# Splitting the weighing of values for one strip of each pair, with exponentials written over the scores

## Chip, cores and metric

One core of a Trainium2 chip runs the whole program. The metric is the device time of one execution in microseconds (us); the times below are of the kernel before, three runs and one profiled execution.

## What is computed

An image batch of 8 images with 128 channels and 56x56 pixels goes through neighbourhood attention (16 heads of 8 channels, a 7x7 window around each pixel) and then through a mixture of eight experts, two of which each pixel takes. The part of the reference that the change touches is the weighted sum of values:

```python
attn = jax.nn.softmax(logits, axis=-1)        # 49 neighbours of each pixel and head
out = jnp.zeros_like(q)
t = 0
for a in range(KSZ):
    va = jnp.take(v, si + a, axis=2)
    for c in range(KSZ):
        vac = jnp.take(va, sj + c, axis=3)
        out = out + attn[..., t, None] * vac
        t += 1
x = x + (out @ proj_w.T + proj_b)             # then a layer norm, the router and the experts
```

## The kernel before

**Two stages.** The attention of all images comes first (until about 2200 us), with the routing of finished pixels beside it; the experts and the final sum follow. The change lies in the first stage alone.

**Tiles.** An image has 14 strips of 4 rows. Two strips make a pair, 7 pairs an image, 56 pairs in all. A strip has 14 tiles of 4x4 pixels; two tiles are a unit, so a pair has 14 units, numbered m = 0 to 13: units 0 to 6 are its first strip (st = 0), units 7 to 13 its second (st = 1). A tile attends to a 10x10 window of keys.

**A unit's way.** TensorE makes the scores (`scores`, L511: 12 matmuls, three 16-bit products for each of four 128x100 blocks, into one of two PSUM banks). VectorE adds the bias and takes the maximum (`add_bias`, L678). ScalarE takes exponentials (`exps`, L1061), TensorE transposes the four blocks (`transposes`, L520), ScalarE copies them to `pt` (`t_evict`, L1069). TensorE weighs: four 32-bit matmuls with `pt` as stationary operand (100 keys x 128 queries) and 65 columns of `vwin` moving (`weigh`, L533). VectorE divides and picks each head's own columns (`sums`, `own_head`, `pick`, L690 to L708), GpSimd splits off the low part (`split_l`, L962), and once per strip TensorE folds the heads (`fold_heads`, L546) and projects (`proj`, L492).

**Order.** Every engine runs the same loop: a pair J, and in it steps m = 0 to 13. At step m TensorE takes the scores of unit m, the transposes of unit m-3 (L_T), and the weighing of unit m-4 (L_V); VectorE picks unit m-5 (L_P), GpSimd splits unit m-6 (L_H). Negative numbers are units of the pair before. FOLD, EVICT and PROJECT follow from L_F. Between these stand the steps of the layer norm and of q, k and v for pair I = J+3 (`A_STEPS`: mean L454 at step 1, variance L459 at 3, q L475 at 9, k L479 at 10, v L485 at 12) and of the router for pair J-2 (`R_STEPS`). Each engine is strictly in this order; semaphores tie the engines together. The loop's code is unrolled over eight pairs, and the loop goes back five times.

**Buffers.** `ps_s`, `ps_t`, `ps_av` and `pt` have two slots each (m % 2), `sc` and `pr` four. So the scores of unit m wait for the maximum of unit m-2, and the copy to `pt` waits for the weighing of the unit two before.

**The sync engine's queue.** SyncE (SP) issues nearly all transfers, in order. Its body for pair J is

```python
store_x1(J - 1, 0); load_x(I + 1)
windows(J, 1, ...)          # 12 transfers, waits av_done: pair J-1 wholly weighed
spread_q(J + 1, 1 - par)    # 16 transfers held<-qring, needed by scores of pair J+1, unit 0
store_x1(J - 1, 1); load_res(J, 0)
windows(J + 1, 0, ...)      # 12 transfers, waits av_done: first strip of J wholly weighed
load_res(J, 1); load_tokens(J - 1, ...); store_v(I)
```

`windows` fetches the 10x10 windows of values of a strip into `vwin` (L343, L346) from the DRAM tensor `v_pix`; it waits until the same half of `vwin` has been read out by the pair before. `spread_q` lays out q of the next pair in `held` (L331), and TensorE waits for it (`q_exp`) ahead of unit 0. `store_v` (L321) writes the values of pair I to `v_pix`.

## Time and profile before

| | us |
|---|---|
| median of three runs (lowest, highest) | 3026.8 (3026.31, 3032.82) |
| the profiled execution's own time | 3022.68 |
| its span, first to last instruction | 3020.9 |

The profile lists, for each engine, how long it was busy, which wait ended its idle time, and rows in order of time. PE is TensorE's matmuls, PEld its weight loads, DVE VectorE, ACT ScalarE, POOL GpSimd, SP (SPq in rows on transfers) SyncE. On TensorE a row's duration runs past the start of the next row, because matmuls are pipelined; what a group costs is read from start to start.

### The profile page before, as it was taken

The page shows a single profiled execution, that of the slowest core. Times are in us where ns is not written, and L with a number is a line of the kernel's source. Part 1 is how long each engine was busy: PE and PEld are TensorE (multiplying, and loading weights), DVE is VectorE, ACT ScalarE, POOL GpSimd, SP SyncE. Part 2 cuts the span into 40 slices and gives each one's busy share as a digit, 9 for nine tenths or more (in the row PEclk, how much of TensorE's full clock was granted, in tenths as well). Part 3 has the DMA queues.
Part 4 walks back from the last instruction along what each step waited for, and adds up shares of the span by engine and source line. Part 5 has one row for each costly group of instructions (what it writes and reads, how often), then busy time and mean ns, then how long its engine had stood idle before and what let it go on. Part 6 is the DMA issues. An engine that isn't in the chain of part 4 may idle for free. (4 is left out here: it accounts for less than half of the span.)

```text
span 3020.9 us, 112796 instructions
## 1 busy us (share of the span) xinstructions
PE 2688.8 (89%) x31346; PEld 2395.9 (79%) x31451; DVE 2269.4 (75%) x12559; ACT 2114.3 (70%) x5724; POOL 1583.9 (52%) x2025
## 2 busy tenths in 40 slices
PE   4789999999999999999999999999939999999733
PEld 2789999899989998999899989999936766776522
DVE  2668888788878887888788868888857888888655
ACT  1567878787878886887787868888847777777500
POOL 2135555455545554555455545555565777777600
PEclk9999999999999999999999999999969999999855
DMA  2665666555546664656566645566645444444399
GB/s 48 153 122 124 129 124 123 112 122 127 126 102 130 124 124 102 130 128 124 101 127 128 129 99 124 125 125 129 132 91 105 97 94 97 97 94 97 101 323 322
DMA packets 714047, 378.50 MB, mean 125 GB/s; under 512 B 422528, under 2 KB 669984, under 8 KB 713504
## 3 DMA queue, kind: packets, MB, share of 16 engines
q1 hardware_dynamic: 660704, 235.97, 40.3%
q10 hardware_dynamic: 24192, 81.67, 9.5%
q0 software_dynamic: 28608, 54.48, 6.1%
q8 instruction: 235, 3.85, 0.6%
q14 instruction: 308, 2.52, 0.3%
HBM read 233.43 MB, written 98.11 MB: 110 GB/s over the span
## 5 line engine op out<-in xcount | busy, mean ns | idle before, releaser
L1061 ACT ACTIVATE pr<-sc,nmx 128x100 f32<-128x100 f32 x3136 | 923.9, 369 | 61.9 <-DVE nmx L678 60.9
L962 POOL TENSOR_TENSOR oml<-om 128x256 f16<-128x256 f32 x784 | 479.6, 612 | 907.3 <-DVE om L708 890.4
L533 PE MATMUL bank<-vwin,pt 100*128 100x65 f32 x6272 | 806.2, 272 | 36.3 <-DVE om L708 28.1
L678 DVE CUSTOM_DVE_ANT_0 sc<-bank,near 128x100 f32<-128x100 f32 x3136 | 633.5, 257 | 253.7 <-PE bank L511 207.8
L533 PEld LDWEIGHTS bank<-vwin,pt 100*128 100x128 f32 x6272 | 773.4, 194 | 54.3 <-ACT pt L1069 39.5
L511 PE MATMUL bank<-kimg,held 128*128 (+2 forms) x9408 | 628.2, 216 | 40.9 <-issue 22.9
L511 PEld LDWEIGHTS bank<-kimg,held 128*128 128x128 bf16 (+1 forms) x9408 | 561.3, 100 | 88.3 <-issue 56.7
L1069 ACT ACTIVATE pt<-bank 100x512 f32<-100x512 f32 x784 | 460.6, 587 | 223.5 <-PE bank L520 208.8
L1367 POOL DMA_INDIRECT yrows<-ye,meta x420 | 449.2, 1070 | 154.6 <-issue 109.8
L930 POOL DMA_INDIRECT xrows<-rows,idx x448 | 433.9, 969 | 114.9 <-issue 75.5
L520 PE MATMUL bank<-cst_sb,pr 128*100 128x128 f32 x3136 | 477.1, 275 | 0.0
L1385 ACT ACTIVATE hf<-bank,b_sb 128x512 f32<-128x512 f32 x420 | 294.3, 701 | 167.5 <-PE bank L1263 167.5
L708 DVE TENSOR_TENSOR om<-bank,orec 128x128 f32<-128x128 f32 x1568 | 382.3, 285 | 32.0
L1314 DVE TENSOR_TENSOR hl<-hf,hh 128x512 bf16<-128x512 f32 x420 | 290.4, 692 | 103.1 <-ACT hh L1385 92.7
L1263 PE MATMUL bank<-xT,held 128*128 128x512 bf16 x1156 | 268.1, 381 | 70.8 <-DMA xT<-xrows 42.2
L520 PEld LDWEIGHTS bank<-cst_sb,pr 128*100 128x100 f32 x3136 | 316.3, 129 | 0.2
L1277 PE MATMUL bank<-held,hh 128*128 x3360 | 292.6, 219 | 0.0
L1277 PE MATMUL bank<-held,hl 128*128 x1680 | 286.8, 219 | 0.0
L1277 PEld LDWEIGHTS bank<-held,hh 128*128 128x128 bf16 x3360 | 262.6, 98 | 24.6 <-issue 0.3
L1263 PEld LDWEIGHTS bank<-xT,held 128*128 x1260 | 115.4, 98 | 190.3 <-issue 65.1
L678 DVE DVE_READ_ACCUMULATOR2_ANT nmx<- 128x1 f32 x3136 | 258.5, 82 | 2.8 <-issue 0.5
L1385 ACT ACTIVATE hh<-bank,b_sb 128x512 bf16<-128x512 f32 x315 | 219.4, 697 | 0.0
(133 smaller groups left out, 3366.8 us busy)
## 6 DMA issues: line engine op xcount, KB each, us to landing
vwin<-v_pix SPq DMA_DIRECT2D x1120, 60.5 KB
near<-bias_rows ACTq DMA_DIRECT2D x112, 600.0 KB, 4.7
y<-yrows SPq DMA_DIRECT2D x112, 224.0 KB, 4.3
held<-qring SPq DMA_DIRECT2D x896, 14.0 KB
v_pix<-vrow SPq DMA_DIRECT2D x56, 225.8 KB
xin<-in_x SPq DMA_DIRECT2D x56, 224.0 KB
xres<-in_x SPq DMA_DIRECT2D x112, 112.0 KB
x<-xres SPq DMA_DIRECT2D x112, 112.0 KB
```

Of the source, the lines that this page charges most:

```text
L511: mm = pe.matmul(ps_s[m % 2][:, 2 * t + blk, :], a_, b_, start=n == 0, stop=n == 2)
L520: mm = pe.transpose(ps_t[m % 2][0:NKEY, k * 128:(k + 1) * 128], pr[:, ring(m, par), k, :], ident)
L533: mm = pe.matmul(ps_av[m % 2][:, 2 * t + blk, :], pt[:, m % 2, 2 * t + blk, :], vwin[:, st, 2 * u + t, 64 * blk:64 * blk + 65], start=True ...
L678: i = v.tensor_tensor_reduce(out=sc[:, ring(m, par), k, :], in0=ps_s[m % 2][:, k, :], in1=near[:, st, ct, k, :], scale=-1.0, scalar=-MASKE ...
L930: g.indirect_dma_start(out=xrows, out_offset=bass.IndirectOffsetOnAxis(ap=idx[:, par, j, n:n + 1], axis=0), in_=rowsi[:, par, j, n, :], in ...
L962: g.tensor_tensor(oml[:, st, u], om[:, st, u], om_h[:, st, u], ALU.subtract).then_inc(s["oml_done"], 1)
L1061: i = a.activation(pr[:, r, k, :], sc[:, r, k, :], ACT.Exp, bias=nmx[:, r, k:k + 1], scale=-1.0)
L1069: i = a.activation(pt[:, m % 2].rearrange("p a q -> p (a q)"), ps_t[m % 2][0:NKEY, :], ACT.Copy)
L1263: mm = pe.matmul(ps_h[f][:, :], a_[:, w], xT[:, r % XR, part, :], start=n == 0, stop=n == 2)
L1277: mm = pe.matmul(o[:, g * C:(g + 1) * C], a_[:, slot, tok], b_[:, w], start=f == 0 and g == 0 and n == 0, stop=f == FC - 1 and g == 3 and ...
L1367: g.indirect_dma_start(out=yrows, out_offset=bass.IndirectOffsetOnAxis(ap=meta[:, r, q, 1:2].bitcast(U32), axis=0), in_=ye[:, r % XR, q, : ...
L1385: j = a.activation(h[:, slot], ps_h[f][:, :], ACT.Relu, bias=b1_sb[:, bass.ds(e * FC + f, 1)])
```

## The change

The first strip of each pair is weighed with split numbers. The exponentials' transpose stays 32-bit in `pt`; its upper 16 bits, read in place, are the high part (`pt_h`, bf16), and GpSimd subtracts them to make a 16-bit low part `pl` (`split_t`, 100x512 elements, once per unit of the first strip). The values are stored a second time, as a bf16 high and an fp16 low part side by side (`vcut`, DRAM tensor `v_cut`), and the first strip's windows are fetched from there. Each of the four 32-bit matmuls of a unit becomes three 16-bit ones. The second strip is weighed as before. The weighing, and what follows it, is put one step later (L_V, L_P, L_H, L_F each +1). ScalarE writes the exponentials over the scores, so `pr` goes, and `add_bias` waits for the transposes of the unit four before instead of its exponentials. ScalarE evicts v twice, VectorE makes its low part (`a_v_l`, step 12), and the 4-element product `true_gap` moves from VectorE to GpSimd. GpSimd's scatters of routed rows move to steps 0 to 3 and 10 to 13.

```diff
-L_T, L_V, L_P, L_H, L_F = 3, 4, 5, 6, 7
+L_T, L_V, L_P, L_H, L_F = 3, 5, 6, 7, 8
-V_DMAS = 16
+V_DMAS = 32
...
+        vwin_h = vwin[:, 0].bitcast(BF16)[:, :, 0:VW]
+        vwin_l = vwin[:, 0].bitcast(FP16)[:, :, VW:2 * VW]
+        pl = asb("pl", [NKEY, 2, 4, 128], FP16)
+        pt_h = pt[:].bitcast(BF16)[:, :, :, 1::2]
...
                     sp.dma_start(dst, vrow[:]).then_inc(s["v_store"], 16)
+                    dst = bass.AP(v_cut.tensor, I * (PAIR * VW), [[VW, HALF], [HALF * VW, NROW], [1, VW]])
+                    sp.dma_start(dst, vcut[:]).then_inc(s["v_store"], 16)
...
-                        src = bass.AP(v_pix.tensor, at + (kr * W + 1) * VW, [[VW, KW], [TS * VW, NTILE - 2], [1, VW]])
+                        src = bass.AP((v_cut if st == 0 else v_pix).tensor, at + (kr * W + 1) * VW, [[VW, KW], [TS * VW, NTILE - 2], [1, VW]])
...
-                    pe.wait_ge(s["th_done"], n + 1)
+                    if st == 0:
+                        pe.wait_ge(s["t_out"], UNITS * J + u + 1)
+                    else:
+                        pe.wait_ge(s["th_done"], n + 1)
...
+                            if st == 0:
+                                p_h, p_l = pt_h[:, m % 2, 2 * t + blk, :], pl[:, m % 2, 2 * t + blk, :]
+                                v_h, v_l = vwin_h[:, 2 * u + t, cols], vwin_l[:, 2 * u + t, cols]
+                                for k, (a_, b_) in enumerate(((p_h, v_h), (p_h, v_l), (p_l, v_h))):
+                                    mm = pe.matmul(at_, a_, b_, start=k == 0, stop=k == 2)
...
+                def a_v_l(I):
+                    v.wait_ge(s["v_h"], I + 1)
+                    for blk in range(2):
+                        cols = slice(65 * blk, 65 * blk + 64)
+                        i = v.tensor_tensor(vcut_l[:, :, cols],
+                                            ps_a[0:HALF, :].rearrange("p (n c) -> p n c", n=NROW)[:, :, 64 * blk:64 * blk + 64],
+                                            vcut_h[:, :, cols], ALU.subtract)
+                    i.then_inc(s["v_out"], 1)
...
-                        v.wait_ge(s["exp_done"], n - RING + 1)
+                        v.wait_ge(s["t_done"], n - RING + 1)
...
-                SCATTERS = {0: (0, 0), 2: (0, 1), 3: (0, 2), 5: (0, 3), 6: (1, 0), 9: (1, 1), 10: (1, 2), 12: (1, 3)}
+                SCATTERS = {0: (0, 0), 1: (0, 1), 2: (0, 2), 3: (0, 3), 10: (1, 0), 11: (1, 1), 12: (1, 2), 13: (1, 3)}
...
+                def split_t(J, m, par):
+                    n = UPP * J + m
+                    g.wait_ge(s["th_done"], n + 1)
+                    g.tensor_tensor(pl[:, m % 2], pt[:, m % 2], pt_h[:, m % 2], ALU.subtract).then_inc(s["t_out"], 1)
...
+                            if L_T <= m < L_T + UNITS:
+                                split_t(*back(J, m, par, L_T))
...
                     for blk in range(2):
-                        i = a.activation(vrow[:, :, 65 * blk:65 * blk + 64],
-                                         ps_a[0:HALF, :].rearrange("p (n c) -> p n c", n=NROW)[:, :, 64 * blk:64 * blk + 64],
-                                         ACT.Copy)
-                    i.then_inc(s["v_out"], 1)
+                        for to in (vrow, vcut_h):
+                            i = a.activation(to[:, :, 65 * blk:65 * blk + 64],
+                                             ps_a[0:HALF, :].rearrange("p (n c) -> p n c", n=NROW)[:, :, 64 * blk:64 * blk + 64],
+                                             ACT.Copy)
+                    i.then_inc(s["v_h"], 1)
...
-                            i = a.activation(pr[:, r, k, :], sc[:, r, k, :], ACT.Exp, bias=nmx[:, r, k:k + 1], scale=-1.0)
+                            i = a.activation(sc[:, r, k, :], sc[:, r, k, :], ACT.Exp, bias=nmx[:, r, k:k + 1], scale=-1.0)
```

On TensorE, steps 3, 4 and the start of step 5 of a pair stood like this (L511 scores, L520 transposes, L533 weighing; L459 is the variance, L557 the router's transpose). The weighings are those of units 13 of the pair before, 0 and 1:

```order
L511 MATMUL bank<-kimg,held 128x100 x12
L520 MATMUL bank<-cst_sb,pr 100x128 x4
L533 MATMUL bank<-vwin,pt 128x65 x4
L459 MATMUL bank<-cst_sb,sq 112x1 x4
L511 MATMUL bank<-kimg,held 128x100 x12
L520 MATMUL bank<-cst_sb,pr 100x128 x4
L533 MATMUL bank<-vwin,pt 128x65 x4
L557 MATMUL bank<-cst_sb,xt 112x128 x4
L511 MATMUL bank<-kimg,held 128x100 x12
L520 MATMUL bank<-cst_sb,pr 100x128 x4
L533 MATMUL bank<-vwin,pt 128x65 x4
```

Now (L520 scores, L529 transposes, L552 32-bit weighing, L550 split weighing, L468 variance, L575 the router's transpose) the same steps weigh units 12 and 13 of the pair before and then unit 0:

```order
L520 MATMUL bank<-kimg,held 128x100 x12
L529 MATMUL bank<-cst_sb,sc 100x128 x4
L552 MATMUL bank<-vwin,pt 128x65 x4
L468 MATMUL bank<-cst_sb,sq 112x1 x4
L520 MATMUL bank<-kimg,held 128x100 x12
L529 MATMUL bank<-cst_sb,sc 100x128 x4
L552 MATMUL bank<-vwin,pt 128x65 x4
L575 MATMUL bank<-cst_sb,xt 112x128 x4
L520 MATMUL bank<-kimg,held 128x100 x12
L529 MATMUL bank<-cst_sb,sc 100x128 x4
L550 MATMUL bank<-vwin,pt 128x65 x2
L550 MATMUL bank<-vwin,pl 128x65
```

The last weighing of the pair before has moved from step 3 to step 4, and the split weighings fill steps 5 to 11. The folds (L546, now L564) have moved from the ends of steps 6 and 13 to the ends of steps 7 and 0 in the same way.

On SP, from the end of one pair's body to the first transfer of `windows(J, 1)`, before (L365 tokens, L321 values, L358 x1 store, L314 input):

```order
L365 DMA xt<-x 128x448 [waits r_logit]
L321 ISA [waits v_out]
L321 DMA v_pix<-vrow 112x4x129
L357 ISA
L358 ISA [waits proj_out]
L358 DMA x<-xres 128x224
L313 REGISTER_ALU
L314 ISA [waits xc_done]
L314 DMA xin<-in_x 128x448
L343 ISA [waits av_done,v_store]
L343 ISA
L343 DMA vwin<-v_pix 10x12x129
```

And now:

```order
L374 DMA xt<-x 128x448 [waits r_logit]
L328 ISA [waits v_out]
L328 DMA v_pix<-vrow 112x4x129
L330 DMA v_cut<-vcut 112x4x129
L366 ISA
L367 ISA [waits proj_out]
L367 DMA x<-xres 128x224
L320 REGISTER_ALU
L321 ISA [waits xc_done]
L321 DMA xin<-in_x 128x448
L352 ISA [waits av_done,v_store]
L352 ISA
```

One transfer of the same size has come in behind the store of the values; everything else of SP's order is as it was.

## Rows read from the trace of the kernel before

**Rows 1.** The page: span, busy time, slices of the span.

```profile
span 3020.9 us, 112796 instructions
PE 2688.8 (89%) x31346; PEld 2395.9 (79%) x31451; DVE 2269.4 (75%) x12559; ACT 2114.3 (70%) x5724; POOL 1583.9 (52%) x2025
PE   4789999999999999999999999999939999999733
```

**Rows 2.** Windows: busy us of each engine (count), clock, DMA share, GB/s.

```profile
1480.00:1517.00 37.00, 36.12 (x446) 34.01 (x443) 30.16 (x208) 29.46 (x89) 19.69 (x29) 1.00 0.62 120
```

**Rows 3.** Timeline of PE: start, us, engine, line, operation, [idle before <-releaser].

```profile
1505.14 1.00 PE L533 MATMUL bank<-vwin,pt 100*128 100x65 f32 x8
...
1506.66 0.17 PE L546 MATMUL bank<-fold_b,oml 128*128 128x16 bf16 x1
1506.90 0.91 PE L511 MATMUL bank<-kimg,held 128*128 x12
...
1508.09 1.00 PE L533 MATMUL bank<-vwin,pt 100*128 100x65 f32 x8
1508.93 0.80 PE L511 MATMUL bank<-kimg,held 128*128 x12
1509.56 0.60 PE L520 MATMUL bank<-cst_sb,pr 128*100 128x128 f32 x4
...
1515.05 1.08 PE L533 MATMUL bank<-vwin,pt 100*128 100x65 f32 x8
...
1517.79 1.00 PE L533 MATMUL bank<-vwin,pt 100*128 100x65 f32 x8
...
1539.51 1.08 PE L533 MATMUL bank<-vwin,pt 100*128 100x65 f32 x8 [0.63 <-DVE om L708]
...
1542.37 1.00 PE L533 MATMUL bank<-vwin,pt 100*128 100x65 f32 x8
1544.12 0.84 PE L511 MATMUL bank<-kimg,held 128*128 x12
```

**Rows 4.** Timeline of SP: start, us, line, transfer, count.

```profile
1512.01 1.44 SPq L321 DMA_DIRECT2D v_pix<-vrow  x1
...
1516.61 4.62 SPq L343 DMA_DIRECT2D vwin<-v_pix  x10
1521.40 1.83 SPq L346 DMA_DIRECT2D vwin<-v_pix  x2
1523.49 13.89 SPq L331 DMA_DIRECT2D held<-qring  x16
1537.67 0.39 SPq L358 DMA_DIRECT2D x<-xres  x1
```

**Rows 5.** The same timeline one pair later.

```profile
1548.42 0.52 SPq L321 DMA_DIRECT2D v_pix<-vrow  x1
```

**Rows 6.** SP's waits, 500 to 2000 us: total us, times, longest.

```profile
SPq L339 <- PE bank L533: 60.3, 34, 2.1
SPq L358 <- DVE xres L718: 53.3, 30, 5.7
SPq L343 <- PE bank L533: 11.8, 5, 3.1
```

**Rows 7.** Transfers by line: count, KB each, median us to landing.

```profile
gath<-pad_rows POOLq DMA_DIRECT2D x16, 18.8 KB, 2.0
```

**Rows 8.** Groups by form: busy us, mean ns, idle before, releaser.

```profile
L962 POOL TENSOR_TENSOR oml<-om 128x256 f16<-128x256 f32 x784 | 479.6, 612 | 907.3 <-DVE om L708 890.4 <-issue 10.1
L935 POOL TENSOR_TENSOR rows<-xnf,rows 112x512 bf16<-112x512 f32 x56 | 65.2, 1164 | 0.1
L1033 ACT ACTIVATE vrow<-bank 112x256 f32<-112x256 f32 x112 | 36.9, 382 | 68.1 <-PE bank L485 68.1
L656 DVE TENSOR_TENSOR qring<-bank,qring 128x224 f32 x96 | 34.3, 400 | 20.4 <-ACT qring L1017 13.7 <-issue 6.7
```

**Rows 9.** Windows where the loop goes back: columns as in Rows 2.

```profile
1461.00:1465.50 4.50, 0.31 (x13) 0.21 (x9) 0.46 (x3) 1.57 (x6) 1.03 (x4) 0.94 0.86 101
1465.50:1475.00 9.50, 9.49 (x55) 8.36 (x56) 3.80 (x25) 3.64 (x9) 2.90 (x4) 0.50 0.57 145
```

More of the change, by code:

```diff
@@ L225, in build @@
         names = """w_in w_scaled w1_in cst_in rpb_in pad_out gath_in turned win_in bias_done zeroed pad_zero
-            x_in mean_done xc_done sq_done sub_done th_done oml_done
+            x_in mean_done xc_done sq_done v_h sub_done th_done oml_done
             var_done ve_done root_done spread_done xn_done q_done q_h q_out k_done k_h k_out v_done v_out v_store q_exp0 q_exp1
-            v_in0 v_in1 s_done max_done exp_done t_done av_done rec_done orec_done om_done
+            v_in0 v_in1 s_done max_done exp_done t_done t_out av_done rec_done orec_done om_done
             o_done o_out proj_done proj_out bias_out near_in0 near_in1 xres_in0 xres_in1 x1_store0 x1_store1
@@ L341, in windows @@
                     for kr in range(KW):
-                        src = bass.AP(v_pix.tensor, at + (kr * W + 1) * VW, [[VW, KW], [TS * VW, NTILE - 2], [1, VW]])
+                        src = bass.AP((v_cut if st == 0 else v_pix).tensor, at + (kr * W + 1) * VW, [[VW, KW], [TS * VW, NTILE - 2], [1, VW]])
                         sp.dma_start(vwin[kr * KW:(kr + 1) * KW, st, 1:NTILE - 1], src).then_inc(s[f"v_in{st}"], 16)
                     for t, c0 in ((0, 0), (NTILE - 1, W - KW)):
-                        src = bass.AP(v_pix.tensor, at + c0 * VW, [[W * VW, KW], [VW, KW], [1, VW]])
+                        src = bass.AP((v_cut if st == 0 else v_pix).tensor, at + c0 * VW, [[W * VW, KW], [VW, KW], [1, VW]])
                         sp.dma_start(vwin[:, st, t], src).then_inc(s[f"v_in{st}"], 16)
@@ L532, in weigh @@
                         for blk in range(2):
-                            mm = pe.matmul(ps_av[m % 2][:, 2 * t + blk, :], pt[:, m % 2, 2 * t + blk, :],
-                                           vwin[:, st, 2 * u + t, 64 * blk:64 * blk + 65], start=True, stop=True)
+                            at_, cols = ps_av[m % 2][:, 2 * t + blk, :], slice(64 * blk, 64 * blk + 65)
+                            if st == 0:
[3 more added lines that the diff above has]
+                                    mm = pe.matmul(at_, a_, b_, start=k == 0, stop=k == 2)
+                            else:
+                                mm = pe.matmul(at_, pt[:, m % 2, 2 * t + blk, :], vwin[:, st, 2 * u + t, cols], start=True, stop=True)
                     mm.then_inc(s["av_done"], 1)
@@ L622, in _ @@
                 v.memset(qexp[:, 1].rearrange("p s t h q -> p (s t h q)"), 0.0).then_inc(s["zeroed"], 1)
+                v.memset(vcut_l[:, :, 64:65], 0.0)
+                v.memset(vcut_h[:, :, 64:65], 1.0)
                 v.memset(vrow[:, :, 64:65], 1.0).then_inc(s["pad_zero"], 1)
@@ L743, in rank @@
                     i.then_inc(s["r_top"], 1)
+                    if not early(c, 1):
+                        v.wait_ge(s["r_gapr"], c)
                     v.tensor_tensor(gap[:], top[:, :, 1], top[:, :, 0], ALU.subtract).then_inc(s["r_gap"], 1)
@@ L754, in pick_two @@
                     v.tensor_tensor(hots[:, par], hot[:, par, 0], hot[:, par, 1], ALU.add).then_inc(s["r_hots"], 1)
-                def true_gap(c, par):
-                    v.wait_ge(s["r_pow"], c + 1)
-                    v.wait_ge(s["r_gap"], c + 1)
-                    v.tensor_tensor(gapr[:], gap[:], rs[:, par], ALU.mult).then_inc(s["r_gapr"], 1)
                 def places(c, par):
@@ L780, in shares @@
                                     ALU.mult).then_inc(s["r_gate"], 1)
-                R_STEPS = {5: (moments,), 6: (spreads, choose), 7: (rank,), 9: (pick_two,), 11: (true_gap, places), 13: (shares,)}
+                R_STEPS = {5: (moments,), 6: (spreads, choose), 7: (rank,), 9: (pick_two,), 11: (places,), 13: (shares,)}
                 def bias_tables():
@@ L823, in body @@
                             LATE_STEPS[m](I)
-                LATE_STEPS = {9: a_q_l, 10: a_k_l}
+                LATE_STEPS = {9: a_q_l, 10: a_k_l, 12: a_v_l}
                 A_STEPS = {1: a_center, 3: a_guess, 8: a_norm}
@@ L918, in root @@
                     g.tensor_tensor(nmr[:, par], nm[:], rs[:, par], ALU.mult).then_inc(s["r_nmr"], 1)
+                    g.wait_ge(s["r_gap"], c + 1)
+                    if not early(c, 1):
+                        g.wait_ge(s["r_eg"], 2 * c)
+                    g.tensor_tensor(gapr[:], gap[:], rs[:, par], ALU.mult).then_inc(s["r_gapr"], 1)
                 def scatter(c, par, j, n):
@@ L1057, in exps @@
                     if subtracted(m):
-                        i = a.activation(pr[:, r], sc[:, r], ACT.Exp)
+                        i = a.activation(sc[:, r], sc[:, r], ACT.Exp)
                     else:
                         for k in range(4):
-                            i = a.activation(pr[:, r, k, :], sc[:, r, k, :], ACT.Exp, bias=nmx[:, r, k:k + 1], scale=-1.0)
+                            i = a.activation(sc[:, r, k, :], sc[:, r, k, :], ACT.Exp, bias=nmx[:, r, k:k + 1], scale=-1.0)
                     i.then_inc(s["exp_done"], 1)
```

9 lines of the change are left out of this document (6 added, 3 removed).

## The prediction

> **What bounds the kernel now.** I read the page first. TensorE is busy 89% of the span and its slices stand at 9 from the fourth to the thirtieth of 40, which is the attention [rows 1]; the slices behind belong to the experts, which the change leaves alone. So the question is what one pair takes. The timeline of PE gives it: unit 0's scores start at 1506.90 and those of the next pair at 1544.12, 37.2 us later [rows 3]. The windows view over 37.0 us of such a pair shows PE busy 36.1, DVE 30.2, ACT 29.5, POOL 19.7, at the full clock, 2.4 GHz [rows 2]. The longest wait of PE in this pair is 0.63 us, ahead of a weighing, for VectorE's `om` [rows 3]. PE is the bound, by its own work.
>
> The view that decides this case is another: the timeline of SP, an engine that no busy share lists. Its requests take time of their own. The 12 of `windows(J, 1)` run from 1516.61 to 1523.23, the 16 of `spread_q(J+1)` from 1523.49 to 1537.38, 0.87 us each [rows 4]. Over 1500 us SP waited 60.3 + 53.3 + 11.8 = 125 us [rows 6], in 1500 / 38.3 = 39 pairs (38.3 with the loop's returns shared out) 3.2 us each. So SP works some 34 us of each pair of 37.2, unseen behind PE.
>
> **The change, part by part.**
>
> *Split weighing, PE.* A 32-bit weighing takes 1508.93 - 1508.09 = 0.84 us from start to start [rows 3]. It becomes 12 matmuls of 65 columns. No row has this shape; two bound it. The 12 score matmuls, also 16-bit, three per block, each with its own weight load and 100 columns, take 1509.56 - 1508.93 = 0.63 us, 52 ns each. The 28 fold matmuls, 16 columns each, stand between 1505.98 (start of the weighing before them, 1505.14, + 0.84) and 1506.90 [rows 3]: 0.92 us, at most 33 ns each. So the unit costs between 0.40 and 0.63 us; I take 0.40, since 65 columns take 27 ns at 2.4 GHz and the fold shows that a weight load of 128 columns fits into 33. It saves 0.44 us (0.21 to 0.44), times 7 units 3.1 us a pair (1.5 to 3.1).
>
> The Trainium skill (TensorE: Matmul & The Clock Gate, "Back-to-back issue gap") gives about 81 ns per matmul for a sustained stream of weight loads and matmuls of 128 columns. Twelve of them would be 0.97 us, worse than the 0.84 removed; the rows' 52 ns at 100 columns speak against it. It is a rival below.
>
> *PE after it.* Work 36.1 - 3.1 = 33.0 us. Were PE the bound still, with its waits grown a little, a pair would take 34.5 to 35.
>
> *One step later, and what that moves on SP.* `windows(J, 1)` waits until unit 13 of the pair before is weighed. Before, that is at step 3: the row at 1515.05 ends at 1516.13, and the first request starts 0.48 us later, at 1516.61 [rows 3, 4]. Now it is at step 4: in the old times the row 1517.79 + 1.00 = 1518.79. Behind this wait on SP stand the rest of `windows`, and then `spread_q(J+1)`, for which the next pair's first scores wait. That closes a circle through two pairs' borders:
> - end of unit 13's weighing to the first request: 0.5 us;
> - 12 + 16 requests, 1516.61 to 1537.38: 20.8 us [rows 4]; with some stalls in other pairs I take 21.2;
> - landing of the last transfer: no row for it; of similar size the `gath` transfers, 18.8 KB, land in 2.0 [rows 7]. Between 1 and 2; I take 1.8;
> - scores of unit 0 to the end of unit 13's weighing: 1518.79 - 1506.90 = 11.9, plus the fold of 0.9 that moves from the end of step 13 into step 0 [rows 3]: 12.8 us. All five weighings in it are still 32-bit.
>
> Sum: 36.3 us. Before, the same circle had the weighing one step and a fold earlier (1516.13 - 1506.90 = 9.2), so 9.2 + 23.5 = 32.7 against a pair of 37.2: 4.5 us of slack, which is why no row shows it. Now it is longer than PE's own path. The PE side of the same stretch: 1518.79 to 1544.12 is 25.3, less 0.9 (fold) and 3.1, plus about 1 of waits that stay because q, k and the router's rows run in series through ACT and DVE: 22.3, where the transfers take 0.5 + 21.2 + 1.8 = 23.5. PE will stand about 1.2 us ahead of unit 0's scores, waiting for `held<-qring`.
>
> *The second store of the values.* One more request on SP. Its own duration is between 0.52 and 1.44 us, as the store of `v_pix` in two adjacent pairs [rows 4, 5], and 0.1 around it. SP's work becomes 34 + 0.6 to 1.5 = 34.6 to 35.5, under 36.3. It is hidden by SP's remaining wait for the weighing; without that cover it costs its full length per pair. What is queued behind it, the x1 store, the input of the next pair and `windows(J, 1)`, keeps 0.8 us of room or more.
>
> *GpSimd.* `split_t` reads 512 elements twice and writes 16 bits, as L935 does, 1.16 us; 7 in a pair 8.1. L962, with half the elements, takes 0.61 at the same rate [rows 8]. POOL goes from 19.7 to about 28 busy us of 36 [rows 2]. Each must be done before the weighing two steps later; it stands behind one `split_l` of 0.61 and, at steps 4 and 8, one or two small powers. Copy to `pt`, split and split weighing in turn, 0.6 + 1.2 + 0.4 plus handovers, come to some 2.5 us for two steps, of which TensorE needs at least 3. Priced at nothing: PE's wait for q covers it.
>
> *ScalarE and VectorE.* Two more evictions at L1033's 0.38 and two subtractions at about L656's 0.40 [rows 8]: 30.2 and 31.0 busy us. `a_v_l` at step 12 holds up `add_bias` of unit 13 by some 1.5 us; the scores two units on wait for that, which PE reaches after the pause for q. Nothing. The exponentials in place, the later buffer wait of `add_bias` (transposes of four units back, finished a step before its scores), the moved `true_gap` and the memsets: nothing, behind PE's and SP's work.
>
> **The sum.** A plain pair goes from 37.2 to 36.3, so 0.9 x 45 = 40 us. Five pairs hold the loop's return: PE stands still 4 us for code and then runs at 1.2 GHz for some 10 [rows 9]. There PE's arrival 1.2 us earlier is not lost, since its wait for code and for q overlap: 2.1 x 5 = 10. The last three pairs have no norm and q steps and gain perhaps 4 together; one more step in the drain costs 2, the extra stores at the start 1. Together 51 us off the profiled execution's 3022.7: 2972. That execution was 4 us under the median of the three runs (3026.8), so for the median **2975 us**.
>
> **Rivals.**
> 1. *The request circle binds* (above): 2975, between 2957 and 2993 if landing and stalls together are 0.4 us off, 45 times. Chance 0.52.
> 2. *PE still binds*, the circle being shorter than I make it (the transfers issue faster when other waits are gone). A pair of 34.8: 2.4 x 50 = 120, some 2905. Against it: 0.87 us per `spread_q` request stands in every pair. 0.12.
> 3. *SP's own work binds*: requests stretch as the `v_pix` store did (0.52 to 1.44) when two large stores follow each other, and the room of 0.8 is used up. At 36.8 a pair 0.4 x 45 + 10 = 28 off: 2998; the range 2993 to 3020. 0.22.
> 4. *No change*: SP at 37.2, which needs 2.5 us more than the store's longer row. 0.05.
> 5. *Slower: GpSimd becomes the bound.* It has 22.1 us of its own, 19.7 [rows 2] and 0.3 around each of 8 scatters; at 37.2 - 22.1 = 15 us for seven splits it decides, 2.15 us each. If a split takes twice L935's row, held up by the busier VectorE, POOL needs 22.1 + 16.3 = 38.4 a pair: +1.2 x 50, 3087. For it: POOL and DVE both get fuller. Against: L962 and L935 have steady means. 0.06.
> 6. *Slower: weight loads pace the split matmuls at 80 ns.* The unit then takes 0.13 longer than before, 0.9 a pair: +45, 3072. 0.03, as the score rows stand against it.
>
> **Chances and range.** About 0.2% (6 us) is what a measurement of this kernel tells from no change. Faster by more: 0.52 + 0.12 + most of 3 = 0.85. Same: 0.05 and the top of 3: 0.06. Slower: 0.09. The range takes in rivals 1 and 3 but for its end and reaches towards 2: 2915 to 3018; the circle's own is 2957 to 2993.
>
> **What the new profile would show.** The 12 split matmuls from start to start about 0.40 us (up to 0.63). SP's requests for `held<-qring` still 13.9 us, starting about 7 us after unit 13's weighing at step 4. PE idle 1 us or so ahead of the first scores of each pair, released by DMA `held<-qring`; if that wait is absent and the pair takes under 35.5, step "circle" is wrong. SP's waits for av_done still there, about 1 us a pair; if they are gone, rival 3. `split_t` at 1.2 us; weighings that wait for `pl` or for `om` by more than 1 us would make POOL or VectorE the bound. The clock should stay full outside the loop's returns; a drop after each pause for q would make the prediction wrong upward.

## The result, and the profile after

The changed kernel takes 3059.97 us (median of 4 runs, 3048.63 to 3067.14), the kernel before 3027.56 beside it (4 runs): ratio 1.0098, 95% interval 1.0070 to 1.0127. It is 1.0% slower. Forecast were 2975 us and a range of 2915 to 3018, with a chance of 0.09 for slower. The profiled execution took 3064.14 us.

The page after: span, then busy time of each engine.

```profile
span 3062.3 us, 117037 instructions
PE 2567.3 (84%) x32914; PEld 2225.8 (73%) x33019; DVE 2329.2 (76%) x12617; ACT 2163.5 (71%) x5836; POOL 1980.6 (65%) x2473
```

Windows after, over 37.0 us of a steady pair, columns as in [rows 2]:

```profile
1571.00:1608.00 37.00, 32.95 (x462) 29.92 (x460) 30.19 (x208) 29.80 (x89) 26.38 (x36) 1.00 0.58 135
```

TensorE has lost 3.2 of its 36.12 busy us [rows 2], and yet the pair hasn't become shorter. Where it stands now, from the timeline of PE (start, us, line, [idle before <-releaser]): step 7's split weighing up to the fold, the wait for q at step 10, steps 13 and 0.

```profile
1310.47 0.22 PE L550 MATMUL bank<-vwin,pt 100*128 100x65 bf16 x2 [0.24 <-DVE om L737]
...
1310.83 0.17 PE L564 MATMUL bank<-fold_b,om 128*128 128x16 bf16 x1
...
1591.07 1.02 PE L488 MATMUL bank<-xn,qkv_w_sb 128*128 128x448 f32 x2 [1.39 <-DVE qring L676]
...
1599.31 0.84 PE L520 MATMUL bank<-kimg,held 128*128 x12
1599.99 0.60 PE L529 MATMUL bank<-cst_sb,sc 128*100 128x128 f32 x4
1601.26 1.08 PE L552 MATMUL bank<-vwin,pt 100*128 100x65 f32 x8 [0.67 <-DVE om L737]
1602.88 0.79 PE L520 MATMUL bank<-kimg,held 128*128 x12
```

The first pair of rows shows the twelve split products of one unit in 1310.83 - 1310.47 = 0.36 us. The third row has 1.39 us of standing still ahead of `a_k`. The last four are step 0: its scores start at 1599.31, those of step 1 at 1602.88, 3.57 us later, 0.67 of them lost to VectorE's `om`. PE's waits, 500 to 2000 us (39 pairs):

```profile
PE bank L488 <- DVE qring L676: 52.4, 39, 1.5
PE bank L552 <- DVE om L737: 34.2, 64, 0.9
PE bank L550 <- DVE om L737: 24.3, 84, 0.6
PE bank L520 <- issue: 20.6, 16, 3.8
PE bank L581 <- ACT xtr L1123: 12.6, 29, 0.7
PE bank L575 <- DMA xt<-x: 8.9, 9, 1.7
PE bank L520 <- DVE nmx L707: 4.0, 3, 1.6
PE bank L520 <- DMA held<-qring: 3.7, 5, 0.9
```

Of these 160.7 us 110.9 end with VectorE, at `qring`, the low part of q, and `om`, a unit's weighed values. The three waits put down to `nmx`, the maximum, are in fact waits for `held` (below). L581, the router's product, waits for ScalarE, L575 for the router's rows `xt`; the kernel before has no wait for either. What VectorE does at the places of these waits, from its timeline at steps 9 and 12:

```profile
1588.28 1.21 DVE L779 CAST atf<-at 112x8 f32<-112x8 uint32 x1
1589.52 0.23 DVE L781 TENSOR_TENSOR hot<-tab,atf 112x64 bf16<-112x64 f32 x1
1589.78 0.17 DVE L785 TENSOR_TENSOR hots<-hot 112x32 bf16<-112x32 bf16 x1
1589.95 0.45 DVE L747 SCALAR_TENSOR_TENSOR xres<-bank,proj_b_sb,xres 128x224 f32<-128x224 f32 x1
1590.32 0.69 DVE L676 TENSOR_TENSOR qring<-bank,qring 128x224 f32 x2
...
1598.79 0.76 DVE L690 TENSOR_TENSOR vcut<-bank,vcut 112x256 f16<-112x256 f32 x2 [1.10 <-ACT vcut L1071]
```

The low part of q, for which PE waits, is the fifth in a row. The low part of the values (L690) stands 1.10 us for ScalarE's four evictions, and `add_bias` of unit 13 stands behind it. SP after (start, us, line, transfer): from the first request of `windows(J, 1)` to the end of the last of `spread_q` it is 1634.50 - 1613.15 = 21.35 us, against 20.8 [rows 4], and the second store takes 0.44.

```profile
1607.33 0.44 SPq L330 DMA_DIRECT2D v_cut<-vcut  x1
...
1613.15 5.57 SPq L352 DMA_DIRECT2D vwin<-v_pix  x10
...
1621.04 13.46 SPq L340 DMA_DIRECT2D held<-qring  x16
```

The last thing is the clock. Before, the trace has it at half outside the loop's returns nowhere from 500 to 2100 us; after, there are seven such stretches, starting at 1017.4, 1229.0, 1406.5, 1727.3, 1870.7, 1915.1 and 2068.7 us, 3.4 to 10.2 us long. Timeline of PE and windows around one of them:

```profile
1870.24 1.00 PE L520 MATMUL bank<-kimg,held 128*128 x12 [1.59 <-DVE nmx L707]
```
```profile
1860.00:1870.00 10.00, 7.77 (x93) 7.00 (x93) 7.97 (x56) 8.76 (x28) 5.82 (x8) 1.00 0.26 53
1870.70:1880.90 10.20, 10.20 (x89) 9.15 (x87) 4.60 (x27) 4.62 (x12) 4.50 (x6) 0.50 0.90 193
```

PE had been busy 7.77 of 10 us with 1.59 of idling at the end; then 10.2 us ran at 1.2 GHz, and the two pairs that this stretch and the one at 1915.1 touch took 40.8 and 40.4 us (products of L463 at 1836.9, 1877.7 and 1918.1).

What stood ahead of the seven is of three kinds. Three (1406.5, 1915.1, 2068.7) came behind a wait of 0.93 us for `om` at step 0, two (1017.4, 1870.7) behind one of 1.48 and 1.59 ahead of unit 0's scores, and two (1229.0, 1727.3) behind one of 1.45 and 1.69 for `xt`. None came directly behind the wait for q. One of the first kind and one of the last:

```profile
1404.81 1.08 PE L552 MATMUL bank<-vwin,pt 100*128 100x65 f32 x8 [0.93 <-DVE om L737]
...
1228.69 0.86 PE L575 MATMUL bank<-cst_sb,xt 128*112 128x128 f32 x4 [1.45 <-DMA xt<-x]
```

The profile puts the wait ahead of 1870.24 down to `nmx`, but of the maxima unit 0's scores need only those up to unit 12, and that one was done at 1866.18, four microseconds before. They wait for `held` as well, whose last request ended at 1867.93, 2.3 us before. The end of unit 12's maximum, and the requests:

```profile
1866.10 0.08 DVE L707 DVE_READ_ACCUMULATOR2_ANT nmx<- 128x1 f32 x1
...
1853.41 14.52 SPq L340 DMA_DIRECT2D held<-qring  x16
```

As much lies between the last request's end and the scores where the profile names `held` (median 2.27 us). All three waits put down to `nmx` are of this kind, so `held` ended eight waits of the changed kernel, 7.7 us in all, and not five.

**The step table.** For each traced kernel I took, from the timeline of PE, the time from the first score row of a step to that of the next, and of the 39 or 40 pairs between 500 and 2000 us the median (rows such as 1599.31 and 1602.88 above). In us:

| step | 5 | 6 | 7 | 8 | 9 | 10 | 11 | 12 | 13 | 0 | 1 | pair |
|---|---|---|---|---|---|---|---|---|---|---|---|---|
| before | 2.67 | 2.57 | 1.95 | 3.24 | 2.71 | 3.49 | 1.90 | 3.70 | 2.78 | 1.96 | 3.13 | 37.02 |
| changed | 2.83 | 1.39 | 2.50 | 2.44 | 3.16 | 4.22 | 1.43 | 3.52 | 2.29 | 3.46 | 2.71 | 37.31 |
| e1 later step alone | 2.83 | 1.86 | 2.58 | 2.84 | 3.10 | 3.11 | 1.90 | 3.69 | 1.87 | 2.64 | 2.71 | 36.48 |
| e3 no second values | 2.83 | 1.41 | 2.51 | 2.43 | 3.14 | 4.25 | 1.46 | 3.49 | 2.12 | 2.66 | 2.71 | 36.36 |
| e5 values' low part later | 2.83 | 1.39 | 2.50 | 2.44 | 3.16 | 4.22 | 1.43 | 3.52 | 2.30 | 2.66 | 3.13 | 36.94 |
| e6 low part of q first | 2.83 | 1.39 | 2.50 | 2.44 | 3.16 | 3.34 | 1.43 | 3.94 | 2.57 | 3.38 | 2.71 | 37.05 |
| e11 values on GpSimd | 2.83 | 1.39 | 2.50 | 2.44 | 3.16 | 4.22 | 1.43 | 3.52 | 2.27 | 2.66 | 2.71 | 36.49 |
| e12 both of e6 and e11 | 2.83 | 1.39 | 2.50 | 2.44 | 3.16 | 3.34 | 1.43 | 3.94 | 2.46 | 2.66 | 2.71 | 36.22 |

Steps 2 to 4, 7.35 us together in all but the first (6.92), are left out; "pair" is the sum of all fourteen medians. It is not the median pair, since long and short steps fall into different pairs. The median pairs are 37.22 us before, 38.02 changed, 36.92 in e1, 36.69 in e3, 37.83 in e5, 37.58 in e6, 36.88 in e11 and 37.37 in e12.

### The profile page after: what moved, and what is told of

Read it like the earlier page. It is cut to its first block and busy times, and to the rows that moved or that the text cites. A ratio compares the mean times of both kernels' runs of the same rounds, so it can differ in the third digit from the quotient of the medians.

```text
span 3062.3 us, 117037 instructions
## 1 busy us (share of the span) xinstructions
PE 2567.3 (84%) x32914; PEld 2225.8 (73%) x33019; DVE 2329.2 (76%) x12617; ACT 2163.5 (71%) x5836; POOL 1980.6 (65%) x2473
## 3 DMA queue, kind: packets, MB, share of 16 engines
q1 hardware_dynamic: 686688, 248.92, 40.8%
## 5 line engine op out<-in xcount | busy, mean ns | idle before, releaser
L1099 ACT ACTIVATE sc<-sc,nmx 128x100 f32<-128x100 f32 x3136 | 921.8, 369 | 45.4 <-DVE nmx L707 44.8
L707 DVE CUSTOM_DVE_ANT_0 sc<-bank,near 128x100 f32<-128x100 f32 x3136 | 631.8, 256 | 208.4 <-PE bank L520 163.6
L520 PE MATMUL bank<-kimg,held 128*128 (+2 forms) x9408 | 627.2, 216 | 53.1 <-issue 27.9
L520 PEld LDWEIGHTS bank<-kimg,held 128*128 128x128 bf16 (+1 forms) x9408 | 549.0, 100 | 102.4 <-issue 73.8
L991 POOL TENSOR_TENSOR pl<-pt 100x512 f16<-100x512 f32 x392 | 407.3, 1039 | 220.7 <-ACT pt L1107 219.1
L529 PE MATMUL bank<-cst_sb,sc 128*100 128x128 f32 x3136 | 483.8, 278 | 0.0
L552 PE MATMUL bank<-vwin,pt 100*128 100x65 f32 x3136 | 418.0, 278 | 57.0 <-DVE om L737 48.4
L552 PEld LDWEIGHTS bank<-vwin,pt 100*128 100x128 f32 x3136 | 399.2, 199 | 79.8 <-ACT pt L1107 64.2
L529 PEld LDWEIGHTS bank<-cst_sb,sc 128*100 128x100 f32 x3136 | 320.8, 131 | 0.3
L707 DVE DVE_READ_ACCUMULATOR2_ANT nmx<- 128x1 f32 x3136 | 258.1, 82 | 0.3
```

The lines of the kernel that those rows point to most:

```text
L520: mm = pe.matmul(ps_s[m % 2][:, 2 * t + blk, :], a_, b_, start=n == 0, stop=n == 2)
L529: mm = pe.transpose(ps_t[m % 2][0:NKEY, k * 128:(k + 1) * 128], sc[:, ring(m, par), k, :], ident)
L552: mm = pe.matmul(at_, pt[:, m % 2, 2 * t + blk, :], vwin[:, st, 2 * u + t, cols], start=True, stop=True)
L707: i = v.tensor_tensor_reduce(out=sc[:, ring(m, par), k, :], in0=ps_s[m % 2][:, k, :], in1=near[:, st, ct, k, :], scale=-1.0, scalar=-MASKE ...
L991: g.tensor_tensor(pl[:, m % 2], pt[:, m % 2], pt_h[:, m % 2], ALU.subtract).then_inc(s["t_out"], 1)
L1099: i = a.activation(sc[:, r, k, :], sc[:, r, k, :], ACT.Exp, bias=nmx[:, r, k:k + 1], scale=-1.0)
```

## The experiments

Theory 1: TensorE's saving is taken up by waits on VectorE and ScalarE, the second values' among them. Theory 2: part of the loss is the clock. Rivals: the circle over SyncE holds the pair; the second store does; GpSimd's split slows VectorE. Ratios are to the kernel before on the same chip, with 95% intervals.

**e1, the later step alone.**

```diff
-L_T, L_V, L_P, L_H, L_F = 3, 4, 5, 6, 7
+L_T, L_V, L_P, L_H, L_F = 3, 5, 6, 7, 8
```

> The kernel before, with only L_V, L_P, L_H and L_F one step later (the weighing stays 32-bit, nothing else is added). The forecast's own step says that this alone closes the circle over SyncE: 36.3 us a pair by that sum, which lies behind TensorE's own 37.2, so no change, within 0.2% of before (plus some 2 us for one more step in the drain). If the one-step delay by itself lets other waits in (the transfers for held come later into the pair), PE shows a wait for held<-qring ahead of the scores of unit 0 and the time rises by 0.5% or more.

3023.07 us, 0.9963 (0.9938 to 0.9988): a small gain where nothing was expected, and no wait that the profile puts down to `held<-qring`. The table says where: steps 13 and 1 give 1.33 us a pair, step 0 takes 0.68, and the others nearly cancel. So the step's move isn't what makes the change slow.

**e2, all the side work, 32-bit weighing.**

```diff
-                            if st == 0:
+                            if False:
                                 p_h, p_l = pt_h[:, m % 2, 2 * t + blk, :], pl[:, m % 2, 2 * t + blk, :]
```

(and the first strip's windows read from `v_pix`)

> The changed kernel with all of its side work (low parts on GpSimd, second eviction, second store, one step later), but the first strip is weighed by the four 32-bit products from the windows of v_pix, so pt and v are read as before and the low parts go unread. It gives the price of the side work without the gain on TensorE. Theory 1 (side work on VectorE and ScalarE makes TensorE wait, at the late rows of q and of om): these waits stay to a part behind the longer products, but some remain, so slower than before by 0.5 to 1.5%, 3040 to 3075, at or just above the changed kernel. Rival (the circle over SyncE alone holds the pair): the circle's 36.3 stays under TensorE's 37.2, so within 0.3% of before.

3121.89 us, 1.0306 (1.0266 to 1.0346). The side work costs twice what theory 1 had said at most, and the rival, the circle alone, falls. Against e1 it costs 3.4%; split weighing then brings back 2.1% (1.0306 to 1.0098). Part of the cost is the clock: eight half-clock stretches stand outside the returns, 500 to 2100 us, each behind a wait of 0.84 to 0.94 us for `om` at step 0.

**e3, without the second values.**

```diff
-V_DMAS = 32
+V_DMAS = 16
...
-                    sp.dma_start(dst, vcut[:]).then_inc(s["v_store"], 16)
...
-                        for to in (vrow, vcut_h):
+                        for to in (vrow,):
...
-                LATE_STEPS = {9: a_q_l, 10: a_k_l, 12: a_v_l}
+                LATE_STEPS = {9: a_q_l, 10: a_k_l}
```

> The changed kernel without the second copy of the values: no second eviction on ScalarE, no subtraction on VectorE at step 12, no second store. The split weighing reads the upper 16 bits of the 32-bit windows for both of its parts, so the low part of v is left out of the result (a copy of the high part stands in its place) while the number and shape of the products stay. Theory 1: add_bias of unit 13 is no longer held up and the weighings at step 0 no longer wait for om, so some 1 us of a pair's waits and part of the clock drops behind them go: 3000 to 3040. Rival (the low part of q is what holds the pair): within 0.3% of the changed kernel. Rival (circle or store on SyncE): SyncE loses the second store, 0.5 to 1.4 us a pair off its own work; the gain is then 20 to 60 us with SyncE's waits for av_done grown.

(Both parts of v are then read from the upper 16 bits of `v_pix`'s windows.)

3004.02 us, 0.9922 (0.9899 to 0.9946): the second values cost 1.8%. Step 0 falls from 3.46 to 2.66 us and step 13 from 2.29 to 2.12; of the half-clock stretches outside the returns, 500 to 2100 us, one is left, of 3.4 us at 1961.4. Step 10 stays at 4.25.

**e4, without GpSimd's split.**

```diff
-                            if L_T <= m < L_T + UNITS:
-                                split_t(*back(J, m, par, L_T))
```

> The changed kernel without GpSimd's split: the low part of the probabilities is a constant zero and the weighing waits for the copy to pt alone, so p_l v_h adds nothing to the result; number and shape of the products stay. If GpSimd's split costs time, by running beside VectorE (the operation at L779 rose from 661 to 1208 ns mean) and so holding up the low part of q, PE's waits at L488 (52 us over 39 pairs between 500 and 2000 us) shrink by a third to a half and the time falls by 15 to 40 us, to 3020 to 3045. If GpSimd's share is nothing (what the forecast priced), it stays within 0.3% of the changed kernel.

3063.95 us, 1.0103 (1.0068 to 1.0138): nothing in the time. Yet its reason was seen. VectorE's groups by form, changed kernel and then e4 (busy us, mean ns):

```profile
L779 DVE CAST atf<-at 112x8 f32<-112x8 uint32 x56 | 57.2, 1021 | 0.0
L781 DVE TENSOR_TENSOR hot<-tab,atf 112x64 bf16<-112x64 f32 x56 | 17.8, 318 | 1.9
```
```profile
L777 DVE CAST atf<-at 112x8 f32<-112x8 uint32 x56 | 8.9, 160 | 0.0
L779 DVE TENSOR_TENSOR hot<-tab,atf 112x64 bf16<-112x64 f32 x56 | 36.1, 644 | 1.9
```

and e4's wait for q:

```profile
PE bank L488 <- DVE qring L674: 30.0, 39, 0.8
```

The two operations take 0.53 us less together. (The 661 ns of the expectation can't be the cast's: it took 160 on average before the change, and `hot`, behind it, 646.) PE's wait for q is 0.57 less a pair (52.4 to 30.0 us in 39), and most of it comes back elsewhere: step 10 is 0.61 us shorter, step 13 is 0.49 longer, and the waits for `held` ahead of unit 0's scores, those put down to `nmx` with them, go from 8 (7.7 us) to 18 (19.1 us). The request circle takes up much of what GpSimd gives back.

**e5, the values' low part one step later** (`12: a_v_l` to `13: a_v_l`).

> The changed kernel with VectorE's low part of the values at step 13 instead of 12, so behind add_bias of unit 13; all the work stays. Without the second values the pair was 0.95 us shorter, 0.8 of it in step 0 (3.46 to 2.66 us). If that came from VectorE standing still for ScalarE's four evictions (41.4 us in 38 pairs, 1.1 each) in front of add_bias, most of it comes back: 0.5 to 0.9 us a pair, 3010 to 3040. If it came from the extra work itself or from the second store, the time stays within 0.3% of the changed kernel.

3042.33 us, 1.0051 (1.0023 to 1.0080). Less comes back than forecast, 0.37 us of a pair (0.5 to 0.9 expected): step 0 gives all of its 0.80 us, step 1 takes 0.42 of it again, since the stall now stands in front of the next `add_bias`.

**e6, the low part of q first.**

```diff
-9: (pick_two,), 11: (places,)
+8: (pick_two,), 11: (places,)
...
+                        if I is not None and m in LATE_STEPS:
+                            LATE_STEPS[m](I)
                         if J is not None and strip_ends(J, m, par, PROJECT):
                             add_res(*strip_ends(J, m, par, PROJECT))
-                        if I is not None and m in LATE_STEPS:
-                            LATE_STEPS[m](I)
```

> The changed kernel with VectorE's order around step 9 changed: pick_two one step earlier, add_res behind the low part of q instead of ahead of it; all the work stays. Theory 1: TensorE's wait for the low part of q (1.38 us in each pair, 52.4 us in 39) is the sum of what stands ahead of it on VectorE; 0.7 to 1.2 us of it goes, and the time falls by 20 to 45 us, to 3015 to 3040. If the pair is held elsewhere (the circle over SyncE, or the waits for om at step 0), the wait at L488 shrinks and another grows by as much: within 0.3% of the changed kernel.

3053.55 us, 1.0084 (1.0055 to 1.0113). The wait at L488 is gone, 0.2 us in all, and step 10 is 0.88 shorter; steps 12 and 13 are 0.70 longer. PE now waits for `om` instead:

```profile
PE bank L552 <- DVE om L737: 46.5, 58, 1.1
PE bank L550 <- DVE om L737: 40.0, 123, 1.2
```

That is 86.5 us where it was 58.5, and the waits for `held`, counted as above, go from 8 to 13 (7.7 to 11.9 us). The second half of what was expected: a wait that shrinks and others that grow by nearly as much.

**e7, q's transfers ahead of the windows** on SyncE (`spread_q(J + 1, ...)` put in front of `windows(J, 1, ...)`).

> The changed kernel with the 16 transfers of spread_q(J+1) put ahead of the 12 of windows(J, 1) on SyncE, so the scores of the next pair no longer depend on the weighing of unit 13: the circle is cut. If the circle holds the pair (the forecast's step), the waits for held<-qring vanish and the time falls by as much as TensorE had been kept, 15 us or more. Theory 1 (held<-qring ends only 5 of 25 waits there, 3.7 us in all; VectorE and ScalarE hold the pair): within 0.4% of the changed kernel, 3048 to 3065.

3202.3 us, 1.0547 (1.0484 to 1.0610): a miss of both. It cuts one dependence and makes another. From e7's waits, of PE and of SP:

```profile
PE bank L552 <- DMA vwin<-v_pix: 74.3, 35, 4.3
...
SPq L367 <- DVE xres L747: 219.6, 36, 10.9
```

The windows now come too late for unit 7 at step 12 (5.99 us instead of 3.52), and what stands behind them on SyncE is late in turn. It says nothing on the circle as it was.

**e8, products that nothing reads** in PE's pauses.

```diff
+                        filler(ps_s[1][0:HALF, 0, 0:96], 32)
                     pe.wait_ge(s["q_out"], I + 1)
...
+                            for _ in range(24):
+                                pe.matmul(ps_s[0][0:HALF, 0, 0:96], strict_b[:], ones_b[:, 0:96], start=True, stop=True)
                         pe.wait_ge(s[f"q_exp{par}"], 16 * HEADS * (J // 2 + 1))
```

> The changed kernel with products that nothing reads, 24 of 112x112x96 ahead of each pair's wait for held<-qring and 32 ahead of each wait for the low part of q, about 1.0 and 1.4 us at the full clock, in banks that are free there and are written over afterwards. Theory 2 (part of the loss is the granted clock, which falls to half behind waits of 1 to 1.5 us and stays there for 3 to 10 us): the drops outside the loop's returns, 7 in the changed kernel from 500 us on, become 0 to 2, and the time falls by 5 to 30 us although TensorE has more to do. If the drops cost nothing or don't come from these waits: the same number of drops, and the time rises by 24 products in each pair, 10 to 50 us.

3054.92 us, 1.0104 (1.0063 to 1.0145). The half-clock stretches outside the returns, 500 to 2100 us, go from seven to two of 3.4 us each, at 920.5 and 1231.1. Over the last 50 pairs the upper quartile falls from 39.3 to 38.0 us and the lower one rises from 37.2 to 37.4. The two that are left stand behind waits for `xt` (2.02 and 1.35 us), where no filler was put; the five behind `om` and `held` have no counterpart. The four runs agree: their mean granted clock is 0.944 to 0.951, the changed kernel's 0.937 to 0.944. So the idling at step 0 does bring drops on; that being rid of them pays isn't shown, since the fillers cost what they bring.

**e9, second values made but not stored** (as e3, with evictions and subtraction kept).

> The changed kernel with both evictions and the subtraction of the second values kept, but not stored; as in the run without second values, the split weighing reads the upper 16 bits of the windows of v_pix for both parts, so the low part of v is left out of the result. It takes apart what the second values cost, 1.8% together. If the cost is on ScalarE and VectorE (step 0 held by the low part's wait in front of add_bias of unit 13), it stays within 0.3% of the changed kernel, 3050 to 3068. If it is the store on SyncE that holds the pair, the time falls to that of the run without second values, 3000 to 3020.

3066.6 us, 1.0136 (1.0098 to 1.0173). No cost of the store on SyncE shows; e3's gain is ScalarE's and VectorE's work.

**e10, both orders** (e5 and e6 together).

> The changed kernel with both orders on VectorE at once: low part of the values at step 13, pick_two at step 8, add_res behind the low part of q. All the work stays. Alone the first took 0.37 us off the median pair (37.31 to 36.94), the second 0.26. If the two waits are independent, the pair comes to 36.7 and the time to 3020 to 3040. If the circle over SyncE holds near 36.3 to 36.5, PE's waits for held<-qring grow from 5 times to most pairs and the rest of the gain stops there: not under 3015.

3044.02 us, 1.0055 (1.0014 to 1.0096), the pair, as a sum of medians, at 36.74: like e5. Here, and in e12, the circle shows more often. PE's wait for it in e10, then in e12:

```profile
PE bank L520 <- DMA held<-qring: 20.4, 18, 2.7
```
```profile
PE bank L521 <- DMA held<-qring: 15.0, 14, 1.7
```

18 and 14 of some 40 pairs, against 8 in the changed kernel.

**e11, the second values on GpSimd.**

```diff
-                LATE_STEPS = {9: a_q_l, 10: a_k_l, 12: a_v_l}
+                LATE_STEPS = {9: a_q_l, 10: a_k_l}
...
+                def a_v_split(I):
+                    g.wait_ge(s["v_out"], I + 1)
...
+                    g.tensor_copy(vcut_h, vrow[:]).then_inc(s["v_h"], 1)
+                    g.wait_ge(s["v_h"], I + 1)
+                    g.tensor_tensor(vcut_l, vrow[:], vcut_h, ALU.subtract).then_inc(s["v_low"], 1)
```

(at step 13; ScalarE evicts once, SyncE waits for `v_low` ahead of the second store)

> The changed kernel with the second copy of the values made by GpSimd: ScalarE evicts once as before the change, and at step 13 GpSimd copies the 112x516 rows to 16 bits and subtracts, some 2.4 us a pair on the engine that has 8 us left by the forecast's count; VectorE's subtraction at step 12 is gone; the second store stays, behind GpSimd. Theory 1 (the second values cost their wait on VectorE and ScalarE): like the run without second values, 2995 to 3025, and faster than before the change. If the second store on SyncE has a share, it ends nearer to 3030. If GpSimd's work slows VectorE beside it, VectorE's add_bias at steps 13 and 0 gets longer and the time stays above 3035.

3017.51 us, 0.9954 (0.9931 to 0.9977): the whole computation of the change, and faster than the kernel before and the changed one. Step 0 is back at 2.66, the pair at 36.49.

**e12, e11 with the order of e6.**

> The same with VectorE's order around step 9 as in the run with the low part of q first. If the wait for the low part of q still holds the pair once the second values are off VectorE and ScalarE, another 0.5 to 1 us a pair goes: 2965 to 2995. If the circle over SyncE, 36.3 us by the forecast, holds it, the pair stays at 36.3 to 36.5, PE waits for held<-qring in most pairs, and the time is within 0.4% of the run without that order.

3027.44 us, 0.9969 (0.9940 to 0.9998). The sum of the step medians is the shortest of all, 36.22, but it misleads: the median pair is 37.37 against e11's 36.88, since pairs near 36.0 and near 37.4 us stand in turn. More pairs wait for `held` and for `om`, and five half-clock stretches stand outside the returns, in e11 three. The time isn't shorter than e11's, as was expected if the circle holds the pair.

**e13, e11 with 32-bit weighing** (the edit of e2).

> The run with the second values made by GpSimd (0.9954 of before), with its first strips weighed by the four 32-bit products instead of the twelve split ones; low parts of p and v are made and stored but go unread. The difference of the two is what the split weighing is worth where the second values no longer stand in its way. If its 3.4 us a pair of TensorE time counted, this one would be 150 us slower, 3150 or more. If the saving is lost in waits of steps 5, 7, 9 and 10, only 0.2 to 1 us a pair of it counts: 3025 to 3060. In the changed kernel itself the same exchange made 62 us (3122 to 3060).

3062.35 us, 1.0096 (1.0067 to 1.0124). Split weighing is worth 1.4% there, some 0.9 us a pair, at the upper end of what theory 1 allowed, and under a third of the 3.4 it saves. The step medians give only 0.17 us of it (36.66 to 36.49); e13 has 41.0 us at half clock outside the returns, e11 13.7.

**e14, neither split.** Later step, exponentials in place, gap's product on GpSimd, moved scatters; 32-bit weighing.

> The changed kernel without either split: no second values, no split of the probabilities, 32-bit weighing. What remains of the change is the later step, the exponentials in place with their later buffer wait, the gap's product on GpSimd and the moved scatters. The forecast priced the last three at nothing: then it is like the run with the later step alone, 0.996 of before, 3015 to 3030, median pair near 36.5. If the exponentials in place cost something (add_bias waits for the transposes of four units back), VectorE waits at add_bias and the time is 0.3% or more above that. Against the run without second values (0.9922) it shows what split weighing and GpSimd's split are worth together with nothing else in the way: 0.2 to 1.5 us a pair by theory 1, 3.4 if TensorE's time were the bound.

3023.44 us, 0.9972 (0.9955 to 0.9989), as the later step alone (0.9963): the three small edits are free. From here to e3 both splits, low part of v left out, bring 0.5%, 0.3 us a pair.

## Why the prediction was wrong

**"It saves 0.44 us ... times 7 units 3.1 us a pair": right.** 0.84 became 0.36, so 3.4 us; PE's busy time of a pair is 32.95 us, forecast 33.0. The trace has 0.36 / 12 = 30 ns for each product. The 81 ns of the Trainium skill (TensorE: Matmul & The Clock Gate, "Back-to-back issue gap") are stated for 128 columns and don't carry over to these 65. The same section's figure for an isolated gap, N / 2.4 + 2.5, gives an estimate of 29.6 for 65 columns, and the trace agrees with it.

**"PE is the bound, by its own work": the first failed step.** It was read from 36.1 busy of 37.0 us. The table shows what such a share hides. Of the seven split weighings, in steps 5 to 11, those in steps 6, 8 and 11 shorten their step (e1 to e3: 0.45, 0.41, 0.44 us). Steps 5 and 9 stay within 0.04, step 7 moves by 0.07, and step 10, where the long weighing had covered the way of q through ScalarE and VectorE, gets 1.14 us longer. The serial ways (q, k, v; the router's rows at step 5, PE's new wait at L581) stood just behind the products. From e1 to e3 the pair gains 0.12 us of the 3.4. The wait for q's low part was 10.1 us in 39 pairs before, 0.26 each, and is 52.4 now, 1.34 each; the prediction had put it into "about 1 of waits that stay".

**"ScalarE and VectorE ... Nothing": the step that set the sign.** The 1.5 us for which `a_v_l` holds up `add_bias` of unit 13 was right in size (1.10 of waiting, 0.67 of work to the next row), and covered by nothing, since "which PE reaches after the pause for q" wasn't so. The weighing in step 0 has to wait for its `om`; e3 and e9 put 1.8% (56 us) on the second values' work, e11 takes it off ScalarE and VectorE with the whole result kept and gets 1.4% back. Without it the change would have been 0.5 to 0.8% faster.

**"One step later ... the request circle": the mechanism is there, and two of its terms were too small.** Its terms in the changed kernel, as medians from 500 to 2000 us: unit 13's weighing to the first request 0.49 us, the requests 21.28, the last of them to unit 0's scores where PE waits for them 2.27 (forecast 1.8), unit 0's scores to the end of unit 13's weighing 13.35 (forecast 12.8). Together they make 37.4, for a forecast of 36.3, as long as the changed kernel's pair. PE waits for `held` 0.2 us a pair and not the 1.2 of the forecast, because its own path came out about as long. The last term has grown by the wait for `om` in step 0: what `a_v_l` costs lies on the circle. Without it, in e11 and e12, that term is 12.45 and the circle 36.5 to 36.6. So the circle is closed, or nearly, in the changed kernel and in e4, e6, e10 and e12, and takes back what is gained elsewhere. In e1 it isn't: its terms sum to 36.1, and in 27 of 35 pairs outside the returns PE idles under 0.1 us ahead of unit 0's scores, so PE's own order holds the 36.48. The gain that the circle left, 0.7 us of a pair, e1 has nearly whole without any split weighing, 0.54. e7 didn't test it.

**"GpSimd ... Priced at nothing": right in the time**, e4 shows it, with 26.4 busy us of 37 and 1.04 us a split (forecast 28 and 1.16), though its 0.57 us at q's low part count only where the circle leaves room. **"The second store ... hidden": right** (e9).

**"A drop after each pause for q would make the prediction wrong upward": in part.** Drops came, behind pauses of 0.9 to 1.7 us, but behind `om`, `held` and `xt` and not behind the pause for q. From 600 to 2110 us the pairs outside the returns exceed the median step sum of 37.3 us by some 30 us in all, the size of the loss; in the kernel before it is 3.5 over its 37.02. 25.7 of the 30 lie in the nine pairs with a half-clock stretch. But e1 exceeds its own sum by 23.5 us and is no slower than before, so the drops alone don't set the sign. e8 says that idling brings them on, not what they cost net.

**The way from before to the changed kernel**: later step and small edits -0.3% (e14), both splits -0.5% (e3), second values by ScalarE and VectorE +1.8%. Open stays why the side work costs more beside 32-bit weighing: e13 is 1.2% over e14, of which its step sum gives only 0.23 us of 36.66; it has 41.0 us at half clock outside the returns, in two stretches behind waits of 1.90 and 1.59 us for `xt`, e14 3.4. Why PE waits for `xt` in e1, e14 and most kernels with the later step, and not in the kernel before, no run took apart.

## What to carry to other kernels

A busy share of 97% on one engine doesn't say that its work is the bound: ask, step by step, what stands just behind each operation that is to be shortened, and count the saving only where nothing does. A wait put into an engine's order in front of work on the critical path costs time even when that engine is idle for 18% of it (here 0.80 us a pair, for 1.10 of waiting and 0.67 of work on VectorE); the same work on an engine off that path (e11) cost some 0.3% (e11 against e3). Where a row waits for several things, look up when each was done before you believe the one that the profile names. Where several chains lie within 2% of each other, removing one moves the time by the distance to the next, and only a run tells which.

## What the hardware showed

A cast of 112x8 on VectorE, 160 ns on average before and in e4, took 1021 in the changed kernel, where it falls beside GpSimd's subtraction and `oml`; a step earlier (e6) it takes 165. There another operation is held up instead, `hots` two rows on, 715 ns for 191. The cast and the two operations behind it took 1.05 us together before, 1.53 in the changed kernel, 1.17 in e6 and 0.98 in e4. The shown one lasts from 1588.28 to 1589.49, until GpSimd is done. GpSimd's timeline there:

```profile
1587.85 1.04 POOL L991 TENSOR_TENSOR pl<-pt 100x512 f16<-100x512 f32 x1
1588.85 0.61 POOL L997 TENSOR_TENSOR oml<-om 128x256 f16<-128x256 f32 x1
```

VectorE's `add_bias` kept its mean: `sc` at L707 256 ns, against 257 at L678 before. Twelve 16-bit products of 65 columns, each with its own 128-column weight load, ran at 30 ns each, the folds' 16 columns at 25. And the granted clock fell to 1.2 GHz for 3.4 to 10.2 us behind single pauses of 0.9 to 1.7 us, in pairs whose products fill 32.95 of 37 us; with two of the pauses filled (e8) two such stretches were left of seven.
